# S5 and MLP outputs computed in token order, the skip term transposed on TensorE, gate rows by a transfer, and new call orders

**Profiler page.** The page is one execution under the profiler, slowest core; times in us unless marked ns, Lnnn a source line. Parts: engine busy times, 40 slices in busy tenths (PEclk is TensorE's granted clock), DMA queues, the critical chain, the costliest instruction groups (busy, mean ns, idle before and its releaser), DMA issues.

```text
span 264.2 us, 5139 instructions
## 1 busy us (share of the span) xinstructions
PE 240.6 (91%) x1854; PEld 229.1 (87%) x1854; DVE 200.1 (76%) x431; ACT 170.7 (65%) x315; POOL 103.8 (39%) x178
## 2 busy tenths in 40 slices
PE   2689989729899999999999999999999999989995
PEld 1486989618799999999999999999999898988994
DVE  0676877797879968995899689967996698677341
ACT  1345656492378678785878587858785669454581
POOL 5775264156336640564046404640464405111000
PEclk9999999976999999999999999999999999999999
DMA  7997273843122124322312323232300200010001
GB/s 218 388 392 199 35 205 117 290 113 91 46 54 61 26 66 107 70 52 85 104 45 59 100 67 68 59 89 74 80 9 11 72 0 4 0 40 2 33 8 40
DMA packets 21994, 23.63 MB, mean 89 GB/s; under 512 B 12673, under 2 KB 17282, under 8 KB 21586
## 3 DMA queue, kind: packets, MB, share of 16 engines
q1 hardware_dynamic: 21008, 22.34, 28.9%
q10 hardware_dynamic: 962, 0.98, 1.4%
HBM read 18.30 MB, written 4.72 MB: 87 GB/s over the span
## 4 chain that ended last, share of the span: by engine, by line
PE 71%; DVE 11%; DMA 7%; SPq 6%; issue 2%; ACT 1%; POOL 0%; DVEq 0%
PE ps L930 14%; PE ps L932 14%; PE ps L931 14%; PE ps L1056 5%; PE ps L1014 5%; PE ps L1086 3%; PE ps L1027 3%; PE ps L1069 3%; DMA vo<-label_values 3%; SPq L365 3%; SPq L375 2%; PE ps L1078 2%; DMA const<-in_const 2%; DMA bout_rows<-in_bout 2%; PE ps L1012 1%
## 5 line engine op out<-in xcount | busy, mean ns | idle before, releaser
L747 ACT ACTIVATE late<-ps,small 128x256 f32<-128x256 f32 x64 | 26.8, 472 | 18.3 <-PE ps L932 18.2
L930 PE MATMUL ps<-m_h,w_h 128*128 128x256 f32 x128 | 37.7, 295 | 0.0
L930 PE MATMUL ps<-gl_h,w_h 128*128 128x256 f32 x128 | 37.3, 291 | 0.0
L932 PE MATMUL ps<-gl_h,w_l 128*128 128x256 f32 x128 | 36.2, 283 | 0.0
L931 PE MATMUL ps<-gl_l,w_h 128*128 128x256 f32 x128 | 36.1, 282 | 0.0
L932 PE MATMUL ps<-m_h,w_l 128*128 128x256 f32 x128 | 35.7, 279 | 0.0
L931 PE MATMUL ps<-m_l,w_h 128*128 128x256 f32 x128 | 35.7, 279 | 0.0
L509 POOL TENSOR_TENSOR soft<-soft,srec 128x640 f32<-128x640 f32 x16 | 22.0, 1375 | 19.3 <-DVE srec L1424 19.2
L1495 DVE TENSOR_TENSOR gl_l<-late,gl_h 128x512 fp32r<-128x512 f32 x32 | 21.4, 674 | 5.5 <-ACT gl_h L750 5.5
L479 POOL TENSOR_TENSOR x_l<-xT,x_h 128x512 fp32r<-128x512 f32 x6 | 7.8, 1295 | 42.8 <-ACT x_h L678 42.8
L931 PEld LDWEIGHTS ps<-gl_l,w_h 128*128 128x128 f32 x128 | 24.4, 191 | 0.0
(11 more groups left out here) (209 smaller groups left out, 698.7 us busy)
## 6 DMA issues: line engine op xcount, KB each, us to landing
adj<-in_adj SPq DMA_DIRECT2D x8, 440.0 KB, 3.6
vo<-label_values SPq DMA_DIRECT2D x8, 320.0 KB
xT<-in_xT SPq DMA_DIRECT2D x8, 256.0 KB, 2.8
late<-in_wmod SPq DMA_DIRECT2D x1, 2048.0 KB, 9.5
x<-in_x SPq DMA_DIRECT2D x8, 256.0 KB, 3.1
stage<-in_w SPq DMA_DIRECT2D x2, 1024.0 KB, 5.6
vo_rows<-vo SPq DMA_DIRECT2D x32, 56.0 KB, 2.1
out<-res SPq DMA_DIRECT2D x7, 256.0 KB, 3.3
```

Of the source, the lines that this page charges most:

```text
L747: act.activation(gl[:, k], bank((PROB, B7)[q % 2], 2, N)[:, k % 2], ACT.Gelu_apprx_tanh, bias=b12[:, k:k + 1]).then_inc(gelu_s, 1)
L930: pe.matmul(out, wh, xh, start=first, stop=False, skip_group_check=True)
L932: return pe.matmul(out, wl, xh, start=False, stop=last, skip_group_check=True)
```

**Old kernel.**

- median of 3 runs: 265.77 us (265.15 to 266.31)
- the profiled execution's own time: 266.16 us
- its span: 264.2 us
- mean granted TensorE clock: 0.987
- TensorE busy: 240.6 us (91%)
- VectorE busy: 200.1 us (76%)
- ScalarE busy: 170.7 us (65%)
- GpSimd busy: 103.8 us (39%)
- TensorE in the chain that ended last: 71%

**Reference program.**

```python
mod = t @ Wm + bm
shift_a, scale_a, gate_a, shift_ff, scale_ff, gate_ff = jnp.split(mod, 6, axis=-1)
y_mod = _ln(y) * (1 + scale_a[:, None]) + shift_a[:, None]
a_y = _s5(y_mod, ...)        # 2.0 * einsum('blp,dp->bld', xs, Cc).real + D_diag * u
y = y + gate_a[:, None] * a_y
...
h = jax.nn.gelu(y_mod @ W1 + b1)
ff_y = h @ W2 + b2
return y + gate_ff[:, None] * ff_y
```

**Patch.**

- The S5 output is computed with the states as the stationary operand and the C weights as the moving one, so it comes out in token order. The gate is multiplied into the C weights once a batch, on GpSimd (`gated_weights`). The skip term, scaled per feature on GpSimd, is transposed on TensorE straight into the same accumulators (`s5_skip`). `gated` and `s5_transposes` are gone.
- The MLP's second matmul takes the gelu parts as the stationary operand and W2 as the moving one. VectorE multiplies the result by the gate rows (`gate_output`) and adds the kept residual; GpSimd adds the gated bias when it keeps that residual (`keep_y2`). `mlp_output`, `mlp_transposes` and `last_transposes` are gone.
- The gates are needed along the free dimension on all partitions. They are transposed once on TensorE, copied by ScalarE, stored to DRAM, and loaded for each batch with a broadcast to 128 partitions (`load_gates`), into one of three buffers.
- The calls of all engines stand in a new order, in the start, in `turn` and in the end.

```diff
@@ S5 output and MLP output on TensorE
-            def s5_out(u):
-                if u == 0:
-                    pe.wait_ge(cw_ready, 1)
-                pe.wait_ge(cz_s, u + 1)
-                for f in range(KT):
-                    last = pe.matmul(bank(B6, KT, N)[:, f], cw[:, f * P:(f + 1) * P], cz, start=True, stop=True)
-                last.then_inc(c_ready, 1)
-
-            def s5_transposes(u):
-                pe.wait_ge(a_ready, KT * (u + 1))
...
+            def s5_skip(u):
+                pe.wait_ge(gdu_ready, u + 1)
+                pe.wait_ge(bu_turned, 3 * (u + 1))
                 for t in range(NT):
                     for k in range(KT):
-                        last = pe.transpose(bank(B6, NT, F)[:, t, k * P:(k + 1) * P],
-                                            aT[:, k, t * P:(t + 1) * P], ident)
-                last.then_inc(at_ready, 1)
+                        pe.matmul(bank(B6, NT, F)[:, t, k * P:(k + 1) * P], gdu[:, k, t * P:(t + 1) * P], ident,
+                                  start=t == 0 and k == 0, stop=False, is_transpose=True, skip_group_check=True)
+
+            def s5_out(u):
+                pe.wait_ge(cwg_ready, u + 1)
+                pe.wait_ge(cz_s, u + 1)
+                for t in range(NT):
+                    last = pe.matmul(bank(B6, NT, F)[:, t], cz[:, t * P:(t + 1) * P], cwg[:], start=False,
+                                     stop=t == NT - 1, skip_group_check=True)
+                last.then_inc(c_ready, 1)
...
-                for f in range(KT):
-                    cols = slice(f * P, (f + 1) * P)
+                for t in range(NT):
+                    rows_t = slice(t * P, (t + 1) * P)
                     for k in (2 * q, 2 * q + 1):
-                        last = three(ps[:, SCORE + f, 0:N], w2_h[:, k, cols], w2_l[:, k, cols], gl_h[:, k],
-                                     gl_l[:, k], k == 0, k == FT - 1)
+                        last = three(ps[:, SCORE + t, 0:F], gl_h[:, k, rows_t], gl_l[:, k, rows_t], w2_h[:, k],
+                                     w2_l[:, k], k == 0, k == FT - 1)
...
@@ gate rows: PE, then ACT, then the SP queue
+            def gate_turns():
+                pe.wait_ge(cols_ready, 1)
+                pe.wait_ge(bwt_copied, 1)
+                pe.transpose(ps[0:B * NJ * KT, PROB, KT * P:KT * P + P],
+                             gate_cols[:].rearrange("p b j k -> p (b j k)"), ident).then_inc(cols_turned, 1)
...
+            def gate_rows_out():
+                act.wait_ge(cols_turned, 1)
+                act.activation(gate_rows[0:B * NJ * KT], ps[0:B * NJ * KT, PROB, KT * P:KT * P + P], ACT.Copy)\
+                    .then_inc(gates_copied, 1)
+                act.wait_ge(gates_copied, 1)
+                act.dma_start(dram["gates"].rearrange("b (r p) -> (b r) p", p=P), gate_rows[0:B * NJ * KT])\
+                    .then_inc(gates_stored, 16)
...
+            def load_gates(u):
+                if u == 0:
+                    sp.wait_ge(gates_stored, 16)
+                if u >= 3:
+                    sp.wait_ge(kept_s, u - 2)
+                    sp.wait_ge(ffg_ready, NT * (u - 2))
+                sp.dma_start(grow[:, u % 3].rearrange("p j f -> p (j f)"),
+                             dram["gates"][u:u + 1].broadcast_to([P, NJ * F])).then_inc(grow_loaded[u % 3], 16)
...
@@ the SP queue's list
             load("w2")
+            load_gates(0)
+            load_gates(1)
+            load_gates(2)
             load_x(1)
             key_blocks(2)
...
@@ GpSimd
+            def gated_weights(u):
+
+                waited(pool, c_ready, u)
+                pool.wait_ge(grow_loaded[u % 3], 16 * (u // 3 + 1))
+                if u == 0:
+                    pool.wait_ge(cw_ready, 1)
+                pool.tensor_tensor(cwg[:], cw[:], grow[:, u % 3, 0], ALU.mult).then_inc(cwg_ready, 1)
+
+            def keep_y2(u):
+
+                pool.wait_ge(y2_ready, u + 1)
+                pool.wait_ge(res_ready, GIVEN + u)
+                pool.wait_ge(grow_loaded[u % 3], 16 * (u // 3 + 1))
+                pool.tensor_tensor(y2_kept[:], y2[:], grow[:, u % 3, 2].unsqueeze(1).broadcast_to([P, NT, F]),
+                                   ALU.add).then_inc(kept_s, 1)
...
@@ ScalarE
-            def mlp_output(u):
-
-                act.wait_ge(cur_g_s, u + 1)
-                for k in range(KT):
-                    act.wait_ge(ff_ready, KT * (GIVEN + u) + k + 1)
-                    act.activation(ffT[:, k], ps[:, SCORE + k, 0:N], ACT.Identity, bias=cur_g[:, 2 + k:3 + k],
-                                   scale=cur_g[:, k:k + 1]).then_inc(ff_copied, 1)
-
-            def keep_y2(u):
...
@@ VectorE
-            def gated(u):
...
+            def gate_output(u):
+                dve.wait_ge(kept_s, u + 1)
+                for t in range(NT):
+                    dve.wait_ge(ff_ready, NT * u + t + 1)
+                    dve.tensor_tensor(ffg[:, t], ps[:, SCORE + t, 0:F], grow[:, u % 3, 1], ALU.mult)\
+                        .then_inc(ffg_ready, 1)
+
...
@@ TensorE, the start around the S5 block of batch 0
             additive(1)
+            s5_weights()
             scores(1, 0)
-            s5_weights()
+            scores(1, 1)
+            gate_turns()
             ln_transposes(0, 0)
-            scores(1, 1)
             s5_in(0)
-            s5_out(0)
+            rowsums(2)
             own_features(1)
             prob_transposes(1, 0)
-            s5_transposes(0)
+            s5_skip(0)
+            attend(1, 0)
             prob_transposes(1, 1)
-            attend(1, 0)
+            s5_out(0)
             attend(1, 1)
-            rowsums(2)
...
@@ VectorE, the same stretch
             aggregate(0, 0)
-            label_counts(2)
+            low_quarter("w1", 2)
+            shift(1, 0)
             normalize(0, 0)
-            low_quarter("w1", 0)
-            shift(1, 0)
             shift(1, 1)
-            scan(0)
             sums(1, 0)
             sums(1, 1)
-            gated(0)
+            scan(0)
+            label_counts(2)
...
@@ TensorE, a turn
             def turn(un, ua, ub, uc):
                 rowsums(ua)
-                mlp_up(uc, 0)
                 features(ua)
                 condition_part(ua)
+                mlp_up(uc, 0)
                 mlp_up(uc, 1)
+                queries(ua, 0)
                 ln_transposes(ub, 0)
-                queries(ua, 0)
+                mlp_up(uc, 2)
+                additive(ua)
                 s5_in(ub)
                 queries(ua, 1)
-                additive(ua)
-                mlp_up(uc, 2)
+                mlp_up(uc, 3)
                 scores(ua, 0)
                 scores(ua, 1)
+                s5_skip(ub)
                 s5_out(ub)
-                mlp_up(uc, 3)
                 mlp_down(uc, 0, ua)
                 mlp_down(uc, 1, ua)
-                s5_transposes(ub)
+                mlp_down(uc, 2, ua)
+                own_features(ua)
                 prob_transposes(ua, 0)
-                mlp_down(uc, 2, ua)
+                mlp_down(uc, 3, ua)
                 prob_transposes(ua, 1)
-                mlp_down(uc, 3, ua)
-                own_features(ua)
+                attend(ua, 0)
                 ln_transposes(ub, 1)
-                mlp_transposes(uc)
-                attend(ua, 0)
                 attend(ua, 1)
...
```

More of the change, by code:

```diff
@@ L59 @@
 SIN_SCALE = 6.2831845
+NJ = 3
 C_ID = 0
@@ L159, in build @@
         gl = late[:, FT * N:2 * FT * N].rearrange("p (k n) -> p k n", n=N)
-        aT, cz, ffT, y2 = (late[:, 2 * k * N:(2 * k + 2) * N].rearrange("p (k n) -> p k n", n=N)
-                           for k in range(4))
+        skip, cz, ffg, y2 = (late[:, 2 * k * N:(2 * k + 2) * N].rearrange("p (k n) -> p k n", n=N)
+                        for k in range(4))
         cz = cz[:, 0]
@@ L302, in build @@
             "pt_ready", "pt_copied", "attended", "y_ready"))
-        cur_a_s, cur_f_s, cur_g_s = sem("cur_a_ready"), sem("cur_f_ready"), sem("cur_g_ready")
+        cur_a_s, cur_f_s = sem("cur_a_ready"), sem("cur_f_ready")
+        cols_ready, cols_turned, gates_copied, gates_stored = (sem(n) for n in (
+            "gate_cols_ready", "gate_cols_turned", "gate_rows_copied", "gate_rows_stored"))
+        grow_loaded = [sem(f"gate_rows_loaded_{k}") for k in range(3)]
+        cwg_ready, kept_s, ffg_ready = sem("gated_c_ready"), sem("y2_kept_ready"), sem("ff_gated")
         stats_s, mv_s, veps_s, rstd_s, ln_s, lnt_ready = ([sem(f"{n}_{k}") for k in range(2)] for n in (
@@ L388, in store @@
                     .then_inc(s_out, 16)
-            for signal, count in ((ff_copied, KT), (ff_ready, KT), (res_ready, 1), (s_out, 16)):
+            for signal, count in ((res_ready, 1), (s_out, 16)):
                 sp.sem_inc(signal, GIVEN * count)
@@ L448, in _ @@
             load_x(B - 1)
-            for u in range(B - 4, B - 1):
+            store(B - 4)
+            load_gates(B - 1)
+            for u in range(B - 3, B - 1):
                 store(u)
```

(136 more changed lines are left out.)

277 lines of the change are left out of this document (126 added, 151 removed).

**Effect.** The kernel now needs 1.3% less time.

| | before | changed |
|---|---|---|
| median | 266.04 us (265.15 to 266.56, 4 runs) | 262.34 us (261.48 to 262.66, 4 runs) |
| ratio to before | | 0.9871, 95% interval 0.983 to 0.9912 |
| profiled execution's own time | 266.16 us | 262.66 us |
| its span | 264.2 us | 260.8 us |
| mean granted TensorE clock | 0.987 | 0.999 |

The kernel is 1.3% faster, 3.4 us of span, where 6.9 us had been forecast. To see where, the span is cut at landmarks that both kernels have: the first matmul of `rowsums(u)`, which opens the turn of batch u, and the last matmul of the MLP.

What follows compares the result with a forecast made beforehand. TensorE work was taken to bound the kernel between 80 and 230 us, latency before 80 us. From 265.8 us, 3.2 for transposes, 0.7 for the end and 3 for the start were subtracted: 258.9 us, range 254.5 to 263.5.

Steps and rivals of the forecast that it cites:

- 32 transposes fewer on TensorE: On TensorE, 32 of 64 output transposes leave: eight groups net at 0.4 us each, 3.2 us saved.
- a shorter end: After the last matmul, a product and an add on VectorE replace gating, transposes and adds: about 0.7 us less.
- a better filled start: Before 80 us, more TensorE work beside the scan of batch 0: an estimated 3 us back from wait and half clock.
- nothing for the work moved to VectorE, GpSimd and the transfers: GpSimd and the DMA queues take on more but have room; no time was added for this in the sum.
- TensorE was full in the middle of the kernel: Between 80 and 230 us TensorE is busy 148.83 of 150 us, so only removed TensorE work shortens the kernel.
- GpSimd has room: GpSimd takes on more work from the change but was said to have room for it; no cost was given.
- The way to the other side: In the start, gate rows 8 us after the scan would idle TensorE and drop its clock: 268 us; slower 0.06.

**Why the prediction was right in direction and half wrong in size.**

The forecast was 258.9 us, 6.9 less than before, from four terms: 32 transposes fewer on TensorE (3.2), a shorter end (0.7), a better filled start (3), and nothing for the work moved to VectorE, GpSimd and the transfers. The kernel took 262.34 us, 0.9871 of before (0.983 to 0.9912). It was faster, and inside the range of 254.5 to 263.5, but by about half of what was forecast. What it gained, 3.4 us of span, came from the start, the last batches and the end; the four turns in the middle, where half of the removed transposes stood, became longer.

**The main cause: the new order put a hole of 0.46 us into every turn, as large as what the change took out of it.** The forecast reasoned that TensorE was full in the middle of the kernel, so that each group of four transposes removed would shorten it by 0.4 us. The price of a group was right: with four transposes put back into each turn at their old place, a turn grew from 26.72 to 27.18 us. What failed was the step from work removed to time saved, which took the order as neutral: in the new order `features`, the first products of a batch, directly follows `rowsums`, and it may not start before VectorE has read its accumulators for the residual y of the batch before. A turn went from 26.56 to 26.72 us. The account of one turn, by the distances between starts on TensorE: transposes -0.44; the wait of `features` for the residual y +0.46; the features products behind that wait +0.12; the S5 output +0.12; MLP products that now follow each other without a break -0.17; the rest +0.07; together +0.16. In the old order `mlp_up`, a matmul group of 1.4 us, stood between `rowsums` and `features` and hid the residual, and with the old order put back the wait was gone. That the hole is real was shown by putting the same four transposes into it: the three turns that have them at their head stayed at 26.7 us, and TensorE was busy for all of it. Over the four turns this is +0.64 us where -1.6 had been forecast, 2.2 of the 3.5 us that were missing.

**"GpSimd has room" was read from its busy share, and that is the second failed step.** GpSimd was busy 39% before and 47% after, but VectorE instructions that read two operands in SBUF, and a cast, took longer when a GpSimd instruction had begun before them. In the changed kernel the scan of batch 0 had products of 1.46 and 1.38 us where the same products took 0.42 before, each ending just behind a GpSimd instruction. The Trainium skill, page "SBUF — State Buffer", section "Who interferes with whom", has it that a VectorE instruction with two SBUF inputs contends with a GpSimd instruction that reads SBUF, and that the later one is blocked until the other ends; the trace agrees, with 58.38 + 1.46 = 59.84 behind GpSimd's end at 59.57. In two other traces with the same start the last product of the scan began first and kept its 0.42 us, and the stretch of the start around it was 0.97 and 0.94 us shorter: that is what one meeting on the path costs.

With the old call order back in the turn alone, three VectorE instructions a turn met GpSimd (0.80, 1.17 and 1.78 us instead of 0.30, 0.20 and 0.68), a turn took 28.3 us and the kernel 269.73 us. With the old orders everywhere it took 279.54 us. Both kept GpSimd's new list. That the meetings make the turn of 28.3 us is read from the trace and was not tested by taking them out; with the old orders everywhere the gate rows also came late. What is shown is that the same new outputs gain 3.7 us in one set of orders and lose 3.7 and 13.5 us in two others. The changed kernel's turn has no such stretched product in it, and pays for that order with the hole. That no order has both, no hole and no meeting, was not shown; the one attempt to fill the hole, with the LayerNorm transposes of the MLP input moved behind the last attention product, delayed the MLP input, brought meetings back and took 276.48 us.

**The start: the wait fell as forecast, the clock stayed up by luck, and the size is open.** TensorE's wait for the first scan fell from 4.64 to 1.78 us. The granted clock, which had fallen to its lower level of 1.2 GHz (0.50) when TensorE idled from 56 to 58 us, stayed at 1.00 in the profiled execution, but fell to 0.50 for some 3 us in three of four other traces with the same start; two of these had the shortest starts of all, so the gain does not hang on the clock. The start got 2.26 us shorter, with 3.4 forecast (3 and one group of transposes); the four others give 2.07 to 4.19, all against the one trace of the kernel before. So the size of this term is neither confirmed nor refuted. Part of the spread is the longer scan: from its first product to its last it took 6.7 us (55.43 to 62.16), 4.3 before (55.20 to 59.51). When one GpSimd call was moved away from it, that part of the start took 0.95 us less, a later VectorE product met the moved call and took 0.81 more, and the kernel took 262.99 us, no faster.

**The end was right.** From the start of the last MLP matmul to the end of the span it takes 3.56 us, 4.40 before: 0.84 less, with 0.7 forecast and, counted with the last group of transposes, 1.1.

**The way to the other side did not come about in this kernel, but it exists.** Gate rows that come late, which the forecast feared, held nothing here: GpSimd's first use of them has no wait. In the old orders, with that use called earlier, GpSimd waited 2.49 us for the transfer and TensorE 2.8 us for GpSimd.

**What to carry to other kernels.**

When TensorE is full and a change takes work out of it, look up what that work, or work moved with it, was hiding: the price of a removed group is paid out only if the next instruction is ready. Before moving work to GpSimd, read when VectorE has instructions with two SBUF inputs, not how busy GpSimd is. A trick that tests a wait cleanly is to put dummy work of known length once into the suspected hole and once beside it: here it cost 0.00 and 0.46 us a turn.

**What the runs showed of the hardware.**

- VectorE instructions were stretched by a GpSimd instruction up to its end: products with both inputs in SBUF from 0.42 to 1.46 us and from 0.68 to 1.78 us, and a cast from SBUF to SBUF of 0.20 us to 1.17 us. The product of 1.78 us outlived one GpSimd instruction (end 166.19) and ran into the next; the GpSimd instruction after it was long too (1.65 us, usually 1.21). VectorE instructions with an input in PSUM kept their time beside GpSimd: bu<-ps,turn_sin took 0.88 us for two at 55.82 in the changed kernel, while GpSimd ran from 55.65 to 56.93.
- The engine that began later is the one that waited: a VectorE product of 0.42 us that began 0.10 us ahead of a GpSimd instruction kept its time, and GpSimd took 1.47 instead of 1.27 us; one that began 0.18 us behind the same instruction took 1.38 us.
- TensorE's granted clock fell to 0.50 during its idle time of 4.64 us in the kernel before. With the changed kernel's start, where TensorE waits 1.7 us for ScalarE, between about 51 and 54 us, it fell to 0.50 behind that wait in three traces and stayed at 1.00 in two; the runs do not show what decides.
- The turns of the changed kernel agree within 0.03 us, in one trace and from one trace to another (26.71 to 26.74 us, also in the run that moved one GpSimd call of the start), while the times of whole executions of one kernel vary by 1 us and more, and the start of the same calls by 2 us. An effect of 0.1 us in a turn can be read from one trace, one of 1 us in the start cannot.
